# A fused state-space and ternary feed-forward layer: h turned by DMA, y gated and turned in other places, the first batch's side work moved

## The chip, the cores and the metric

The kernel runs on one core of a Trainium2 chip. The metric is the device time of one execution in microseconds. Engines are named as in the profile: PE is TensorE's matmul, PEld its weight load, DVE is VectorE, ACT ScalarE, POOL GpSimd, SP SyncE, which here issues every DMA.

## What is computed

Input x is 4 batches of 512 tokens of 256 channels. After a layer norm without weights, two branches read the same xn, and the output is x + s * silu(g).

```
proj = xn @ in_proj_w.T                       # gate 512, xBC 768, dt 64
xBC  = silu(causal 4-tap convolution(xBC))    # x 512, B 128, C 128
y    = ssd(x * softplus(dt), dt * A, B, C) + D * x        # 64 heads of 8, state 128
hg   = y * silu(gate)
s    = (hg * rsqrt(mean(hg^2) + eps) * norm_w) @ out_proj_w.T

gu   = xn @ ternary(w_gate_up).T              # 2 x 1024
h    = silu(gate) * up
hn   = h * rsqrt(mean(h^2) + eps)
g    = hn @ ternary(w_proj).T                 # 256
out  = x + s * silu(g)
```

## The kernel before

The 2048 tokens are cut into 16 tiles of 128 tokens, four to a batch. A preamble turns and projects batch 0, quantises the feed-forward weights and prepares the decays. Then each engine runs its own hand-written `sequence(b)` of four tiles, with semaphores between them, so the order of work on an engine is the order of the source.

One tile t (i is its number in the batch) on TensorE: `gate_up` (line 439) makes gate and up of 512 hidden columns in two banks, in two halves q 0 and 1. `prepare` makes C by B of the next tile. `carry` puts the incoming state into the scan's bank. `turn_h(t-1)` (line 479) turns the normed h of the tile before in eight 128x128 transposes into banks 4 and 5. `stage` 0 to 4 (line 456) are the five products of the scan, out of vt; between them VectorE scales the bank (`scale`, line 1064). `ffn_down(t-1)` (line 487) is the second feed-forward product in 16 matmuls, of h in two float16 parts, hhiT and hloT. `turn_y(t-1)` turns the gated y after stage 2, `fold` makes the tile's own state, `mamba_down(t-1)` the output projection at the end. In between, `side(b, i, j)` holds the next batch's front work (projections of the gate and of the convolution's channels, transposes, exponents of the decays), at the places that the table FRONT (line 83) gives. In batch 0 its parts turn_x, dt and gate are left out (EARLY), since the preamble has done them for batch 1. DT_AT (line 89) places the twelve VectorE steps of softplus (`dt_step`, line 993).

The h path of a tile: VectorE multiplies silu(gate) by up (`half`, line 1083). ScalarE sums squares (`norm_h`), POOL takes the power -0.5 (line 871), ScalarE scales h into hn in float32 (`scale_h`, line 738). In the next tile TensorE turns hn; ScalarE copies the banks into hhiT (float16) and VectorE subtracts that for hloT (`split_h`, lines 743 and 1088).

The y path: VectorE adds the scan to y (`add_y`, line 1069) late in the tile. POOL gates it at the start of the next tile (`gate_y`, line 890), ahead of `pre`, ScalarE norms and copies it (`norm_y`, `turn_y`).

The scan's operand: VectorE and ScalarE fill home (`home_x`, `home_g`). SP (`spread_rows`, line 338) waits until all pieces of the round before have landed, writes home to scratch in DRAM, waits for that, and issues 15 reads of rows of scratch into vt. VectorE (`pre`, line 1044; `mask`, line 1058) and POOL (`pre`, line 876) multiply vt by decays and masks. After that SP stores the output of tile t-1.

VectorE's tile: home_x of the next tile, half 0, scale 0, split_h, scale 1, split_h, skip (line 1035), half 1, scale 2, mask, scale 3, side work, new_state, add_y, more side work, pre and mask for the next tile, mamba_out.

The queue of SP that the change touches:

```
            for t in range(TILES):
                if t < TILES - 1:
                    spread_rows(t + 1, (t + 1) % TPB)
                if t > 0:
                    store(t - 1)
```

Of the kernel before, what the change touches and what calls it, by code (L numbers as in the profile page):

```python
# [90 lines left out]

def parts_of(b, i, j):

    if b + 1 < BATCH:
        yield from ((b + 1, part, k) for part, k in FRONT.get((i, j), []) if b > 0 or part not in EARLY)
    if b + 2 < BATCH:
        yield from ((b + 2, part, k) for part, k in FRONT.get((i - TPB, j), []))
# [8 lines left out]
def before(kind, i):  # L106

    return sum(part == kind for (tile, _), parts in FRONT.items() if 0 <= tile < i for part, _ in parts)
# [8 lines left out]
EARLY = "turn_x", "dt", "gate"  # L117
# [50 lines left out]
def build(nc, x_in, wi_in, wo_in, wf_in, cw_in, cb_in, dtb_in, alog_in, d_in, nw_in, const_in, scr, out):  # L168
    with ExitStack() as ctx:
# [27 lines left out]
        def segm(k):  # L197
# [44 lines left out]
        h, hn = hh[:, 0, :], hh[:, 1, :]  # L242
# [26 lines left out]
            gu_ps ffn_silu ffn_h h_sumsq h_var h_rstd h_norm  # L269
            hT_ps hhi_sb hlo_sb ffn_ps ffn_out  # L270
# [33 lines left out]
        def _(sp):  # L304
# [48 lines left out]

            def store(t):
# [14 lines left out]
        def _(pe):  # L369
# [109 lines left out]
            def turn_h(t):  # L479
                pe.wait_ge(s["h_norm"], t + 1)  # L480
                for g in range(2):
                    for j in range(4):
                        c = 4 * g + j
                        last = nc.tensor.transpose(TB[g][:, P * j:P * (j + 1)], hn[:, P * c:P * (c + 1)], ident)
                    last.then_inc(s["hT_ps"], 1)

            def ffn_down(t):
                n = 0
                for g in range(2):
                    pe.wait_ge(s["hlo_sb"], 2 * t + g + 1)  # L490
                    for c in range(4 * g, 4 * g + 4):
                        for half in (hhiT, hloT):
                            last = mm(OB[:, 0:DM], half[:, P * c:P * (c + 1)],  # L493
                                      wq[:, KT * 2 * HALVES + c // 2, DM * (c % 2):DM * (c % 2 + 1)],
                                      start=n == 0, stop=n == 2 * HT - 1)
                            n += 1
# [47 lines left out]
            def sequence(b):  # L544
                more = b < BATCH - 1
                for i in range(TPB):
# [6 lines left out]
                    elif more:  # L553
                        pe.wait_ge(s["conv_d"], (b + 1) * NCH + before("conv", i))
                        pe.wait_ge(s["gate_silu"], (b + 1) * TPB + before("gate", i))
                    gate_up(b, i, 0)
# [703 lines left out]
```

## Time and profile before

| | |
|---|---|
| time, median of 3 runs | 437.42 us (436.64 to 438.21) |
| the profiled execution | 436.27 us, span 434.5 us |
| mean TensorE clock granted | 0.973 of full speed |
| busy: PE, DVE, ACT, POOL | 362.2, 311.1, 222.6, 170.9 us |
| preamble, up to the first gate/up product of the tiles | 77.0 us |
| tiles t0 to t15 | 77.0 to 423.0 us |
| after the last tile | 11.5 us |

The profiled execution lies 1.8 us above its span and 1.15 us below the median. A busy share is an average over stages with different limits, and matmuls are pipelined, so the starts of successive matmuls say more than their durations.

### The profile page before, as it was taken

What the parts mean: (1) busy time and instruction counts of PE and PEld (TensorE: products, weight loads), DVE (VectorE), ACT (ScalarE), POOL (GpSimd) and SP (SyncE); (2) the same over time, 40 slices, a digit from 0 to 9 for tenths busy, and PEclk for the clock granted to TensorE, in tenths of its full rate; (3) what the DMA queues carried; (4) which work ended last, traced back from release to release, by engine and by line L of the source; (5) the groups of instructions that cost most, each with busy time, mean ns of one, the idle gap of its engine ahead of it and who ended that gap; (6) DMA issues with size and microseconds to landing.
All of it is one profiled execution on the core that took longest, in us unless ns stands there. A gap on an engine that the chain in (4) does not pass through costs nothing.

```text
span 434.5 us, 4946 instructions
## 1 busy us (share of the span) xinstructions
PE 362.2 (83%) x1508; PEld 209.5 (48%) x1508; DVE 311.1 (72%) x552; ACT 222.6 (51%) x413; POOL 170.9 (39%) x173
## 2 busy tenths in 40 slices
PE   1989582769939899998989898988989899999994
PEld 1543271225515556544444556545554566555553
DVE  3879999868785783759797783668896737668541
ACT  1688684143413858463434758363534766443442
POOL 1057657334042160606142340607061416366442
PEclk9999979798979999999999999999999999999999
DMA  7631604232314032322314031322323042333400
GB/s 234 203 94 48 195 30 123 85 120 74 113 44 128 25 113 82 100 93 92 103 46 135 26 124 59 119 77 87 108 84 111 32 126 100 131 128 110 138 27 24
DMA packets 22410, 42.25 MB, mean 97 GB/s; under 512 B 4208, under 2 KB 8944, under 8 KB 22256
## 3 DMA queue, kind: packets, MB, share of 16 engines
q1 hardware_dynamic: 22384, 41.94, 29.7%
q8 instruction: 12, 0.20, 0.2%
q14 instruction: 14, 0.11, 0.1%
HBM read 34.59 MB, written 7.34 MB: 97 GB/s over the span
## 4 chain that ended last, share of the span: by engine, by line
PE 48%; DVE 32%; issue 9%; ACT 8%; DMA 1%; POOL 0%; POOLq 0%; DVEq 0%; ACTq 0%
PE bank L466 14%; PE bank L446 8%; PE bank L397 8%; DVE ca L1022 5%; DVE bank L1067 4%; DVE vt L1062 3%; PE bank L509 3%; PE bank L431 3%; PE bank L493 3%; DVE hh L1086 2%; DVE vt L1166 2%; PE bank L476 2%; PE bank L391 2%; PE bank L384 2%; ACT ca L675 2%
## 5 line engine op out<-in xcount | busy, mean ns | idle before, releaser
L466 PE MATMUL bank<-vt 128*128 128x512 f32 x160 | 83.2, 618 | 19.8 <-DVE bank L1067 12.6
L1022 DVE SCALAR_TENSOR_TENSOR ca<-bank,convw,ca 128x511 f32<-128x511 f32 (+2 forms) x72 | 53.8, 748 | 23.3 <-ACT ca L675 21.3
L675 ACT ACTIVATE tf<-bank 128x512 f32<-128x512 f32 x32 | 19.1, 597 | 82.7 <-PE bank L446 82.7
L1067 DVE TENSOR_TENSOR bank<-bank,expo 128x512 f32<-128x512 f32 x60 | 41.7, 695 | 25.4 <-PE bank L466 25.4
L882 POOL TENSOR_TENSOR vt<-vt,expo 128x512 f32<-128x512 f32 x48 | 51.5, 1093 | 7.4 <-DMA vt<-scr 7.4
L446 PE MATMUL bank<-wq,xhi 128*128 128x512 bf16 x128 | 40.4, 399 | 15.0 <-DVE wq L1174 6.9
L899 POOL TENSOR_TENSOR xall<-xall,fout 128x256 f32<-128x256 f32 x16 | 16.5, 1031 | 91.6 <-DVE fout L1097 91.6
L871 POOL TENSOR_TENSOR hr<-hv,mhalf 128x1 f32<-128x1 f32 x16 | 8.6, 538 | 104.8 <-ACT hv L675 104.8
L466 PEld LDWEIGHTS bank<-vt 128*128 128x128 f32 x160 | 28.2, 193 | 43.4 <-issue 28.9
L397 PE MATMUL bank<-xnT,wi 128*128 128x512 f32 x96 | 45.5, 596 | 1.4 <-DVE ca L1022 0.9
L446 PE MATMUL bank<-wq,xlo 128*128 128x512 bf16 x128 | 40.7, 402 | 0.0
L675 ACT ACTIVATE ca<-bank,convb,convw 128x512 f32<-128x512 f32 x24 | 18.7, 778 | 37.4 <-PE bank L397 37.4
L391 PE MATMUL bank<-wi,xnT 128*128 128x512 f32 x64 | 31.7, 630 | 0.9 <-ACT sgate L675 0.9
L509 PE MATMUL bank<-wo,hgT 128*128 128x256 f32 x128 | 30.3, 380 | 1.5 <-ACT hgT L675 1.5
L1086 DVE TENSOR_TENSOR hh<-tf,bank 128x512 f32<-128x512 f32 x32 | 21.9, 683 | 12.8 <-ACT tf L675 12.6
L446 PEld LDWEIGHTS bank<-wq,xhi 128*128 128x128 f16 x128 | 12.4, 101 | 37.7 <-issue 17.2
L431 PE MATMUL bank<-da_all,cst 128*128 128x256 f32 x88 | 22.1, 390 | 9.4 <-ACT xnat L675 4.8
L397 PEld LDWEIGHTS bank<-xnT,wi 128*128 128x128 f32 x96 | 17.9, 190 | 24.6 <-issue 20.4
L493 PE MATMUL bank<-wq,hhiT 128*128 128x256 bf16 x128 | 28.8, 273 | 1.1 <-DVE hloT L1090 1.1
L493 PE MATMUL bank<-wq,hloT 128*128 128x256 bf16 x128 | 28.8, 272 | 0.0
L509 PEld LDWEIGHTS bank<-wo,hgT 128*128 128x128 f32 x128 | 24.0, 190 | 8.6 <-issue 6.0
L675 ACT ACT_TABLE_LOAD x20 | 25.7, 1283 | 1.1 <-PEq L1249 0.7
(101 smaller groups left out, 708.9 us busy)
## 6 DMA issues: line engine op xcount, KB each, us to landing
scr<-home SPq DMA_DIRECT2D x16, 320.0 KB, 2.2
vt<-scr SPq DMA_DIRECT2D x16, 250.0 KB
vt<-scr SPq DMA_DIRECT2D x16, 220.0 KB
vt<-scr SPq DMA_DIRECT2D x32, 100.0 KB
vt<-scr SPq DMA_DIRECT2D x16, 200.0 KB
hh<-in_wf SPq DMA_DIRECT2D x6, 512.0 KB, 3.8
vt<-scr SPq DMA_DIRECT2D x16, 187.5 KB
vt<-scr SPq DMA_DIRECT2D x32, 75.0 KB
```

What stands on the lines that cost most here:

```text
L391: last = mm(dst[:], xnT[:, bb % 2, k, P * i:P * (i + 1)], wi[:, k, 0:DIN], start=k == 0, stop=k == KT - 1)
L397: last = mm(dst[:], wi[:, k, DIN + P * c:DIN + P * (c + 1)], xnT[:, bb % 2, k, :], start=k == 0, stop=k == KT - 1)
L431: last = mm(TB[r % 2][:, n:n + TPB * HEADS], segm(k), da, start=True, stop=True)
L446: last = mm(dst[:], tokens(half, k, (b % 2) * SEQ + P * i, P), wq[:, 2 * HALVES * k + c0 + q, :], start=n == 0, stop=n == 2 * KT - 1)
L466: last = mm(SCAN[i % 2][:], vt[:, i % 2, k, DIN:VCOLS], vt[:, i % 2, k, 0:DIN], start=i == 0 and k == 0, stop=k != 3, skip_group_check=True)
L493: last = mm(OB[:, 0:DM], half[:, P * c:P * (c + 1)], wq[:, KT * 2 * HALVES + c // 2, DM * (c % 2):DM * (c % 2 + 1)], start=n == 0, stop=n ...
L509: last = mm(MB[:, 0:DM], hgT[:, P * c:P * (c + 1)], wo[:, c, :], start=c == 0, stop=c == DIN // P - 1)
L675: nc.scalar.activation(out_ap, in_ap, func, **kw).then_inc(s[name], 1)
L882: tt(v, v, decay((b % 2) * TPB + i, k), ALU.mult).then_inc(s["pre_p"], 1)
L1022: stt(ca[:, c % 2, sh:SEQ], src[:, 0:SEQ - sh], convw[:, c, tap:tap + 1], ca[:, c % 2, sh:SEQ], ALU.mult, ALU.add).then_inc(s[name], 1)
L1067: v.tensor_tensor(acc, acc, decay((b % 2) * TPB + i, E_SCALE + k), ALU.mult).then_inc(s["scaled"], 1)
L1086: v.tensor_tensor(h[:, 512 * q:512 * (q + 1)], tf[:, q, :], UB[:], ALU.mult).then_inc(s["ffn_h"], 1)
```

## The change

- TensorE no longer turns h. `scale_h` on ScalarE writes the high float16 part directly, before turning, in place of hn (the same bytes hold both parts); `split_h` on VectorE makes the low part in one pass of 1024 columns, in h's own tile, ahead of pre. SP issues two DMA transposes, SBUF to SBUF, after the 15 reads of the next tile and ahead of the store. `ffn_down` waits for both in one wait (hT_in).
- POOL gates y at the end of its own tile, after the power of h and before join. TensorE turns y(t-1) before stage 0 of tile t, where it turned h; ScalarE norms and copies y there.
- TensorE's `carry` stands before `prepare`; VectorE's scale 0 before half 0.
- In batch 0 the convolutions 0, 1 and 2 of batch 1 and the dt steps have places of their own (FIRST, FIRST_DT).

```diff
+FIRST = {(0, 1): [("conv", 0)], (1, 0): [("conv", 1)], (1, 2): [("conv", 2)]}
+FIRST.update({at: parts for at, parts in FRONT.items() if at[0] >= 2})
+FIRST_DT = {(0, 0): range(0, 2), (0, 3): range(2, 5), (1, 1): range(5, 7), (1, 3): range(7, 9), (2, 0): range(9, 12)}
...
-        h, hn = hh[:, 0, :], hh[:, 1, :]
+        h = hh[:, 0, :]
+        hsplit = hh[:, 1, :].bitcast(F16)
+        hhi, hlo = hsplit[:, 0:HID], hsplit[:, HID:2 * HID]
...
+            def turn_h(t):
+                sp.wait_ge(s["hlo_sb"], t + 1)
+                if t > 0:
+                    sp.wait_ge(s["ffn_ps"], t)
+                for half, turned in ((hhi, hhiT), (hlo, hloT)):
+                    sp.dma_start_transpose(turned[:].rearrange("p (c t) -> p c t", t=P), half)\
+                        .then_inc(s["hT_in"], 16)
...
                     spread_rows(t + 1, (t + 1) % TPB)
+                turn_h(t)
                 if t > 0:
                     store(t - 1)
...
-            def turn_h(t):
-                pe.wait_ge(s["h_norm"], t + 1)
-                for g in range(2):
-                    for j in range(4):
-                        c = 4 * g + j
-                        last = nc.tensor.transpose(TB[g][:, P * j:P * (j + 1)], hn[:, P * c:P * (c + 1)], ident)
-                    last.then_inc(s["hT_ps"], 1)
-
             def ffn_down(t):
-                n = 0
-                for g in range(2):
-                    pe.wait_ge(s["hlo_sb"], 2 * t + g + 1)
-                    for c in range(4 * g, 4 * g + 4):
-                        for half in (hhiT, hloT):
...
+                pe.wait_ge(s["hT_in"], 32 * t + 32)
+                for n in range(2 * HT):
...
                     gate_up(b, i, 0)
+                    if i > 0:
+                        carry(b, i)
...
                     if i < TPB - 1:
                         prepare(b, i + 1)
-                    if i > 0:
-                        carry(b, i)
...
-                        turn_h(t - 1)
+                        turn_y(t - 1)
...
                     side(b, i, 0)
-                    if t > 0:
-                        turn_y(t - 1)
...
-            turn_h(TILES - 1)
...
                 act.wait_ge(s["ffn_h"], t * 2 + 2)
-                run(hn, h, ACT.Square, "h_sumsq", accum_out=hss[:])
+                if t > 0:
+                    act.wait_ge(s["hT_in"], 32 * t)
+                run(hh[:, 1, :], h, ACT.Square, "h_sumsq", accum_out=hss[:])
...
-                run(hn, h, ACT.Copy, "h_norm", scale=hr[:])
-
-            def split_h(t):
-                for g in range(2):
-                    act.wait_ge(s["hT_ps"], t * 2 + g + 1)
-                    run(hhiT[:, 512 * g:512 * (g + 1)], TB[g][:], ACT.Copy, "hhi_sb")
+                run(hhi, h, ACT.Copy, "hhi_sb", scale=hr[:])
...
-                        split_h(t - 1)
+                        norm_y(t - 1)
+                        turn_y(t - 1)
...
-                    if t > 0:
-                        gate_y(t - 1, i - 1, (t - 1) % (2 * TPB))
...
                     rsqrt(hv[:], hr[:], "h_var", "h_rstd", t + 1)
+                    gate_y(t, i, t % (2 * TPB))
                     if t > 0:
                         join(t - 1, i - 1)
...
-            def split_h(t, g):
-                dve.wait_ge(s["hhi_sb"], t * 2 + g + 1)
-                v.tensor_tensor(hloT[:, 512 * g:512 * (g + 1)], TB[g][:], hhiT[:, 512 * g:512 * (g + 1)],
-                                ALU.subtract).then_inc(s["hlo_sb"], 1)
+            def split_h(t):
+                dve.wait_ge(s["hhi_sb"], t + 1)
+                stt(hlo, h, hr[:], hhi, ALU.mult, ALU.subtract).then_inc(s["hlo_sb"], 1)
...
-                    if t > 0:
-                        dve.wait_ge(s["h_norm"], t)
-                    half(b, i, 0)
                     if i > 0:
                         scale(b, i, 0)
                     if t > 0:
-                        split_h(t - 1, 0)
+                        dve.wait_ge(s["hlo_sb"], t)
+                    half(b, i, 0)
                     scale(b, i, 1)
-                    if t > 0:
-                        split_h(t - 1, 1)
...
                     side(b, i, 3)
+                    split_h(t)
                     if ahead:
                         pre(nb, ni)
```

## Rows read from the trace of the kernel before

**Rows 1.** The page, part 4: the chain that ended last, by engine

```profile
PE 48%; DVE 32%; issue 9%; ACT 8%; DMA 1%; POOL 0%; POOLq 0%; DVEq 0%; ACTq 0%
```

**Rows 2.** Windows by tile (t2, t6, t13, t14, tail): length, busy and (count) of each engine

```profile
116.80:150.00 33.20, 25.02 (x94) 13.57 (x93) 25.00 (x45) 14.46 (x28) 9.10 (x10) 0.90 0.22 73
...
219.50:245.80 26.30, 22.61 (x94) 12.83 (x93) 20.74 (x34) 12.98 (x24) 8.84 (x9) 1.00 0.25 80
...
376.10:391.60 15.50, 14.96 (x69) 8.69 (x68) 11.50 (x21) 6.62 (x14) 8.85 (x9) 1.00 0.39 130
391.60:407.50 15.90, 14.98 (x69) 8.70 (x68) 11.41 (x20) 6.62 (x14) 8.89 (x9) 1.00 0.37 120
...
423.00:434.50 11.50, 5.39 (x37) 4.20 (x35) 2.26 (x4) 2.77 (x7) 3.20 (x4) 1.00 0.07 23
```

**Rows 3.** Timeline of SP's queue in batch 3: start, duration, issues

```profile
365.04 0.34 SPq L344 DMA_DIRECT2D scr<-home  x1
...
375.90 0.46 SPq L350 DMA_DIRECT2D vt<-scr  x1
...
381.54 0.34 SPq L344 DMA_DIRECT2D scr<-home  x1
...
399.23 0.34 SPq L344 DMA_DIRECT2D scr<-home  x1
```

**Rows 4.** Timeline of POOL in t15; in brackets idle before, and what ended it

```profile
415.97 1.07 POOL L882 TENSOR_TENSOR vt<-vt,expo 128x512 f32<-128x512 f32 x1 [2.07 <-DMA vt<-scr]
```

**Rows 5.** DMA view: queue with packets and share; issues, KB each, to landing

```profile
q1 hardware_dynamic: 22384, 41.94, 29.7%
...
hh<-in_wf SPq DMA_DIRECT2D x6, 512.0 KB, 3.8
...
out<-xall SPq DMA_DIRECT2D x16, 128.0 KB, 1.7
```

**Rows 6.** Groups by form: busy, mean ns of one, idle before

```profile
L1090 DVE TENSOR_TENSOR hloT<-bank,hhiT 128x512 f16<-128x512 f32 x32 | 21.8, 683 | 0.8 <-ACT hhiT L675 0.5
L892 POOL TENSOR_TENSOR hg<-y,sgate 128x512 f32<-128x512 f32 x16 | 20.2, 1265 | 1.1 <-DVE y L1073 1.1
...
L675 ACT ACTIVATE hhiT<-bank 128x512 f16<-128x512 f32 x32 | 17.3, 592 | 7.8 <-PE bank L484 7.8
...
L1009 DVE SCALAR_TENSOR_TENSOR dacc<-dacc,dw 128x256 f32<-128x256 f32 x16 | 6.8, 424 | 0.4
```

**Rows 7.** Timeline of VectorE and TensorE from the end of t13 into t14

```profile
390.76 0.68 DVE L1051 TENSOR_TENSOR sst<-home,expo 128x512 f32<-128x512 f32 x1
...
394.42 1.04 PE L484 MATMUL bank<-cst,hh 128*128 128x128 f32 x8
...
394.84 0.69 DVE L1067 TENSOR_TENSOR bank<-bank,expo 128x512 f32<-128x512 f32 x1
...
395.68 1.10 PE L466 MATMUL bank<-vt 128*128 128x512 f32 x2 [0.23 <-DVE bank L1067]
...
399.19 0.27 PE L493 MATMUL bank<-wq,hhiT 128*128 128x256 bf16 x1
```

**Rows 8.** Timeline of VectorE in t5, a pass of 0.28 elsewhere

```profile
203.53 0.98 DVE L1041 SCALAR_TENSOR_TENSOR coef<-dt_all,gdiag,dskip 128x64 f32<-128x64 f32 x1
```

**Rows 9.** Timeline of TensorE in t7: the exponents

```profile
257.44 3.42 PE L431 MATMUL bank<-da_all,cst 128*128 128x256 f32 x14 [0.73 <-issue]
```

**Rows 10.** Timeline of VectorE and TensorE from t1 into t2

```profile
115.58 1.75 DVE L1001 RECIPROCAL dneg<-dneg 128x256 f32<-128x256 f32 x1
...
122.61 0.68 DVE L1051 TENSOR_TENSOR sst<-home,expo 128x512 f32<-128x512 f32 x1
...
127.18 2.05 PE L466 MATMUL bank<-vt 128*128 128x512 f32 x2 [6.57 <-DVE bank L1067]
```

**Rows 11.** Timeline of TensorE after t15

```profile
423.04 1.04 PE L484 MATMUL bank<-cst,hh 128*128 128x128 f32 x8
425.15 0.27 PE L493 MATMUL bank<-wq,hhiT 128*128 128x256 bf16 x1 [1.07 <-DVE hloT L1090]
```

More of the change, by code:

```diff
@@ L89, with places @@
 DT_AT = {(1, 0): range(0, 2), (1, 1): range(2, 5), (1, 2): range(5, 9), (1, 3): range(9, 12)}
+FIRST = {(0, 1): [("conv", 0)], (1, 0): [("conv", 1)], (1, 2): [("conv", 2)]}
+FIRST.update({at: parts for at, parts in FRONT.items() if at[0] >= 2})
+FIRST_DT = {(0, 0): range(0, 2), (0, 3): range(2, 5), (1, 1): range(5, 7), (1, 3): range(7, 9), (2, 0): range(9, 12)}
+def places(b):
+    return FRONT if b > 0 else FIRST
 def parts_of(b, i, j):
     if b + 1 < BATCH:
-        yield from ((b + 1, part, k) for part, k in FRONT.get((i, j), []) if b > 0 or part not in EARLY)
+        yield from ((b + 1, part, k) for part, k in places(b).get((i, j), []))
     if b + 2 < BATCH:
@@ L103, in used_before, with before @@
     return [sum(p == kind for p, _ in USES[:max(n, 0)]) for kind in ("conv", "gate")]
-def before(kind, i):
-    return sum(part == kind for (tile, _), parts in FRONT.items() if 0 <= tile < i for part, _ in parts)
+def before(b, kind, i):
+    return sum(part == kind for (tile, _), parts in places(b).items() if 0 <= tile < i for part, _ in parts)
 START = [("turn_x", 0), ("dt", 0), ("gate", 0), ("gate", 1), ("weights", 0), ("gate", 2), ("gate", 3),
@@ L116 @@
          ("decays", 1)]
-EARLY = "turn_x", "dt", "gate"
 WF_IN = "wf_even_in", "wf_odd_in"
@@ L476, in fold @@
                 mm(SCAN[(i + 1) % 2][:], bnat[:, i, :], sst[:], start=True, stop=True).then_inc(s["item_ps"], 1)
-            def turn_h(t):
-                pe.wait_ge(s["h_norm"], t + 1)
-                for g in range(2):
-                    for j in range(4):
-                        c = 4 * g + j
-                        last = nc.tensor.transpose(TB[g][:, P * j:P * (j + 1)], hn[:, P * c:P * (c + 1)], ident)
-                    last.then_inc(s["hT_ps"], 1)
-            def ffn_down(t):
-                n = 0
-                for g in range(2):
-                    pe.wait_ge(s["hlo_sb"], 2 * t + g + 1)
-                    for c in range(4 * g, 4 * g + 4):
-                        for half in (hhiT, hloT):
[L493 to L496, printed above, removed]
+            def ffn_down(t):
+                pe.wait_ge(s["hT_in"], 32 * t + 32)
+                for n in range(2 * HT):
+                    c = n // 2
+                    last = mm(OB[:, 0:DM], (hhiT, hloT)[n % 2][:, P * c:P * (c + 1)],
+                              wq[:, KT * 2 * HALVES + c // 2, DM * (c % 2):DM * (c % 2 + 1)],
+                              start=n == 0, stop=n == 2 * HT - 1)
                 last.then_inc(s["ffn_ps"], 1)
@@ L553, in sequence @@
                     elif more:
[L554 to L555 removed]
+                        pe.wait_ge(s["conv_d"], (b + 1) * NCH + before(b, "conv", i))
+                        pe.wait_ge(s["gate_silu"], (b + 1) * TPB + before(b, "gate", i))
                     gate_up(b, i, 0)
+                    if i > 0:
+                        carry(b, i)
                     if t > 1:
@@ L937, in _ @@
                 sequence(b)
-            gate_y(TILES - 1, TILES - 1, (BATCH - 1) % 2 * TPB + TPB - 1)
             norm_y(TILES - 1, TILES - 1)
@@ L1108, in side @@
                 if b < BATCH - 1:
-                    for step in DT_AT.get((i, j), []):
+                    for step in (DT_AT if b > 0 else FIRST_DT).get((i, j), []):
                         dt_step(b + 1, step)
```

10 lines of the change are left out of this document (2 added, 8 removed).

## The prediction

> Times are in us. Tiles are t0 to t15, four to a batch; a tile begins where TensorE starts its first gate/up product (line 446).
>
> **What bounds the kernel now.** I read the page first, for the shares and the chain that ended last: TensorE 48% of it, VectorE 32%, DMA 1% [rows 1]. Then I cut the span at the tile starts [rows 2]. The reader is to see three regimes. In batch 0 (t0 to t2) VectorE's order of work decides: t2 lasts 33.2 though TensorE is busy 25.0 of it. In batches 1 and 2 TensorE sets most of the pace: in t6 it is busy 22.6 of 26.3. In batch 3, without the next batch's front work, a tile lasts 15.5 or 15.9, of which TensorE is busy 15.0. After t15 a tail of 11.5 runs alone. Last I read the queue of SP and who waits for it. Each tile has 16 issues, home to scratch and scratch to vt in 15 pieces. In batch 3 SP's write of scratch starts at 365.04, 381.54 and 399.23, 16.5 and 17.7 apart: longer than the tile [rows 3]. SP waits there until the last piece of the round before has landed (line 343). So the DMA round is already slower than the tile, and in t15 POOL waits 2.07 for it, until 415.97 [rows 4]. In t13's round the last issue starts at 375.90 and the next write of scratch at 381.54: 5.6, where a small store lands in 1.7 when the queue is free [rows 3, 5]. I read this as a backlog in the queue.
>
> **The change part by part.**
>
> *h on DMA: what goes.* TensorE loses eight 128x128 transposes a tile. One group starts at 394.42; pipelined, it holds the engine 0.87 (eight starts, 0.11 apart) [rows 7]. ScalarE loses two copies hhiT of 0.59, VectorE two subtractions of 0.68 from PSUM [rows 6].
>
> *What VectorE gets back.* One pass of 1024 columns, hlo = h x r - hhi. The nearest row of that form is line 1009: 256 columns in 424 ns; a pass of 512 columns of two operands (line 1090) takes 683 [rows 6]. So 256 columns more cost some 0.26, and 1024 cost 0.42 + 3 x 0.26 = 1.2. Its work is thus what it was (2 x 0.60 at their spacing), but it moves ahead of sst, the two pre and the mask, which the next tile's stage 0 needs. In t13 sst starts at 390.76, right behind add_y, and the scaling that released stage 0 at 394.84 [rows 7]. With 1.2 put in ahead of it, and half 0 (0.6) and the 0.3 that half 0 had waited for ScalarE taken from ahead of it, stage 0 is released 0.3 later. POOL's gate_y (mean 1.27 in rows 6) now starts at the same moment, right after y. Where VectorE and POOL both work in SBUF they hold each other up: the coef pass of 0.28 took 0.98 at 203.53 [rows 6, 8]. I bound this at 0 to 1.1 a tile and take 0.3.
>
> *y earlier.* The four transposes of y (0.43) take the place of h's eight (0.87) before stage 0, mostly where TensorE waited for VectorE anyway (0.23 in t14, rows 7), and leave the path after stage 2. Counting both, a tile in batch 3 becomes 15.5 - 0.43 + 0.3 + (0 to 0.6 for POOL): between 15.0 and 16.0. I take 15.4, so 0.4 less over the three tiles whose length counts. In t5 and t6 the same sum gives +0.15 and +0.45 at stage 2; in t7 and t3 VectorE has slack, the idle 0.73 before the exponents (they wait for hgT) disappears [rows 9], and 0.7 and then 0.2 come back. A batch in the middle gains 0.3. At t11 to t12 no layer norm work follows, and 1.5 comes back.
>
> *First batch.* No work disappears. In t1 all twelve dt steps lie ahead of sst, the reciprocal alone 1.75; sst comes at 122.61, and stage 0 of t2 at 127.18, after TensorE has been idle 6.57 [rows 10]. The new places take eight dt steps out of t1 (1.7 for the reciprocal, seven of 0.3 to 0.45, 4.5 in all) and put three taps in (2.3): -2.2. The split adds 1.2; half 0 behind the scaling takes 0.6 off in t1 and again in t2; t0, where taps went out and five dt steps came in, hands on 0.5. -2.2 + 1.2 - 1.2 - 0.5 = -2.7, of which the taps of the convolution moved to t1, waiting for ScalarE, give 0.3 back: -2.4. t2 takes the three last dt steps (1.35) while TensorE works. Ends 0 and -4.
>
> *Sum of the compute engines, without DMA.* -2.4 (batch 0), -0.3 and -0.3 (batches 1, 2), -1.5 (into t12), -0.4 in batch 3: t15 would end 4.9 earlier.
>
> *What the transposes cost.* Two a tile, 256 KB each, on SP's queue. No row shows one. Bounds: from below a plain transfer of 512 KB in one piece, 3.8 from issue to landing [rows 5], of which about 2.1 is movement once the 1.7 of the smallest store is taken off. From above: q1's 22384 packets filled 29.7% of 16 engines' 434.5, that is 92 ns each [rows 5]; as 256-byte rows each transpose would be 64 packets an engine, 5.9, the pair 11.8. I take 2.7 of queue time and 4.5 to landing, near the lower end, since the size is the same and only the pieces are smaller. In batches 0 to 2 that is hidden: h is split some 0.7 after the tile's start, and line 493 starts at 7.6 after it (t14: 399.19) [rows 7], so 6.5 of cover. If the cover goes, ffn_down stalls by the difference, and everything behind it on TensorE.
>
> The Trainium skill (Advanced Engine Details and Errata, X-Bar Transpose (TRN2)) states that such transposes are as fast as regular DMAs; by that the pair would take 2 of queue time, and the sum below would be 2 less. No row here shows it.
>
> *In batch 3 the cover goes.* The transposes of tile t are issued behind the 15 pieces for t+1, whose last pieces land 17 after their write of scratch. The write of scratch for t15 starts behind two more pairs. Before: v4 of t15 lands at 415.97. Now: that less 3.8 (the first write of scratch in t12 is that much earlier) plus 2 x 0.9 (the part of a pair's 2.7 that the wait for the pieces, 1.8 of latency, does not cover) = 414.0. The pair of t14 lands behind it at 414.0 - 1.0 + 2.7 = 415.7, and ffn_down in t15 starts there instead of 415.10. Behind it come 1.75 + 0.86 + 1.0 + 1.72 + 1.73 = 7.1, TensorE's work of t15, so t15 ends at 422.8, against 423.04 [rows 11]. The 4.9 are nearly gone: the DMA round has taken them.
>
> *Tail.* Before: from t15's end at 423.04 to ffn_down at 425.15, 2.1 [rows 11]. Now split 0.5 after the end, then 4.5 for the pair: 5.0, with nothing beside it. +2.9. The 9.35 from 425.15 to the end stay.
>
> *Sum.* Span 434.5 - 0.2 + 2.9 = 437.2. The profiled run took 436.27, the median is 437.42, 1.15 more. So 437.4 + 2.7 = **440.1**.
>
> **The rivals.**
>
> A, faster. The transposes are not held behind the pieces, because the backlog sits on few of the engines or is only latency, and they land in 3.5. Then t15 ends 4.9 earlier, the tail costs 1.9: 434.4; with batch 0's upper end 432.8. For it: mean DMA share is 0.39 at most in batch 3 [rows 2], so most engines are idle. Against it: SP's wait of 5.6 after its last issue [rows 3]. The point that decides: a pair's landing in t15 before about 410.
>
> B, same. Queue time 2 and landing 4: 1.4 less in the DMA round, 0.5 less in the tail, 438.
>
> C, slower. VectorE's front of the tile pays 1.1 instead of 0.3 for POOL in each of 15 tiles (+12), or the pair needs 6: 450.
>
> D, much slower. Each 128x128 block is paid for by its packets, 11.8 a pair. Then a middle tile stalls 14 + 0.7 - 7.3 = 7.4, twelve times 89; batch 3's DMA round becomes 28.8 instead of 15.5, 40; the tail 12: about 575. For it only the upper bound in rows 5. The Trainium skill (VectorE: DVE Perf Modes, The three transpose paths) gives 1309 ns for a block on DMA against 390 on TensorE and advises TensorE where PSUM will do; sixteen blocks one by one would be 21 a tile.
>
> E, the change's batch 0 part does nothing, as VectorE's sum of work there is unchanged: +2.4 in batch 0, but the DMA round then starts later too: 442.5. It lies in the forecast's range.
>
> **How the numbers follow.** Forecast (with E) 0.46, own range 438.8 to 447; A 0.24; B 0.14; C 0.10; D 0.06. The range reaches from 432.5 to 455 and leaves out D and the ends of A and C. A measurement can tell about 0.3% (1.3) from no change: faster, below 436.1, is A, 0.24; same is B, 0.14; slower is the rest, 0.62.
>
> **What would show it.** In the changed profile: stage 0 of t2 near 124.6 instead of 127.18; idle ahead of ffn_down, named DMA hhiT or hloT, in t13 to t15 of 1 to 3 each, none in batches 1 and 2; starts of t4 and t8 2 to 3 earlier; t15's end within 1 of 423; ffn_down in the tail 5 after t15's end. Landing of a transpose above 6, or an idle ahead of ffn_down in t5, makes C or D. No wait for hT in batch 3 makes A. If t2's stage 0 has not moved, the sum of batch 0 was wrong.

## The result, and the profile after

The change makes the kernel slower: 451.20 us (median of 4 runs, 449.93 to 452.15) against 437.05 (436.64 to 438.21) for the kernel before beside it, a ratio of 1.0316 (95% interval 1.0294 to 1.0337). The forecast had the sign, not the size: +2.7 where +14.1 was measured. The profiled execution's span went from 434.5 to 449.7, +15.2.

Times are in us. First the tile starts, from the same cut of the span as in [rows 2]:

| stretch | before | after | difference | forecast |
|---|---|---|---|---|
| up to t0 | 77.0 | 77.5 | +0.5 | 0 |
| t0 to t3 (batch 0) | 95.5 | 95.8 | +0.3 | -2.4 |
| t4 to t11 (batches 1, 2) | 189.8 | 192.4 | +2.6 | -2.1 |
| t12 to t14 | 45.2 | 49.4 | +4.2 | with t15: |
| t15 | 15.5 | 16.8 | +1.3 | +4.3 |
| tail | 11.5 | 17.7 | +6.2 | +2.9 |

The windows of the changed kernel for t2, t6, t13, t14 and the tail, in the columns of [rows 2]; the third column from the right is the granted clock, where 1.00 is 2.4 GHz and a share of a stretch at 1.2 GHz lowers the mean:

```profile
123.20:152.60 29.40, 24.69 (x83) 13.46 (x84) 22.01 (x38) 13.38 (x23) 8.57 (x9) 0.88 0.37 99
220.40:249.10 28.70, 23.19 (x83) 12.35 (x84) 22.40 (x37) 12.17 (x22) 8.57 (x9) 0.94 0.33 93
381.10:397.50 16.40, 14.31 (x60) 7.85 (x61) 12.45 (x20) 5.54 (x12) 9.88 (x10) 1.00 0.68 151
397.50:415.20 17.70, 14.18 (x60) 7.76 (x61) 12.20 (x20) 5.54 (x12) 9.89 (x10) 1.00 0.67 152
432.00:449.70 17.70, 8.22 (x29) 5.58 (x28) 1.19 (x3) 1.68 (x5) 3.38 (x4) 0.71 0.20 44
```

TensorE has h's eight transposes less in t6 and is yet busy longer there than before (23.19 against 22.61 in [rows 2]): part of t6 runs at half clock, where the row of before has 1.00. So does half the tail. In t13 and t14 the clock is full, TensorE is busy less than before, and the tile is still longer.

The page after, its chain by engine, the queue of the transfers and the landings, against [rows 1, 5]:

```profile
PE 41%; DVE 28%; issue 9%; SPq 9%; ACT 7%; DMA 4%; POOL 1%; POOLq 0%; DVEq 0%; ACTq 0%
...
q1 hardware_dynamic: 56176, 50.33, 41.6%
...
hhiT<-hh SPq DMA_TRANSPOSE x16, 3.2
hloT<-hh SPq DMA_TRANSPOSE x16, 3.1
```

SP's queue and DMA, 1% together before, now hold 13% of the chain. The transposes added 33792 packets and 11.9 points of the queue's time: (0.416 x 449.7 - 0.297 x 434.5) x 16 / 33792 is 27 ns for each, not the 92 ns of a packet before.

Who waited for whom, in us in total, number of times, longest; then the forms by line against [rows 6]:

```profile
PE bank L486 <- DVE bank L1065: 27.1, 10, 8.1
...
L503 PE MATMUL bank<-wq,hhiT 128*128 128x256 bf16 x128 | 30.3, 281 | 8.2 <-DMA hloT<-hh 8.2
L892 POOL TENSOR_TENSOR hg<-y,sgate 128x512 f32<-128x512 f32 x16 | 24.5, 1532 | 21.2 <-DVE y L1071 21.2
L1088 DVE SCALAR_TENSOR_TENSOR hh<-hh,hr 128x1024 f16<-128x1024 f32 x16 | 21.2, 1327 | 3.3 <-ACT hh L681 3.3
L1049 DVE TENSOR_TENSOR sst<-home,expo 128x512 f32<-128x512 f32 x12 | 12.1, 1010 | 0.0
```

On average the split costs 1.33 (forecast 1.2), gate_y 1.53 instead of 1.27, sst 1.01 where it took 0.68. The timeline from t13 into t14, against [rows 7], shows where the means come from:

```profile
395.79 0.69 DVE L1071 TENSOR_TENSOR y<-bank,y 128x512 f32<-128x512 f32 x1 [1.36 <-PE bank L486]
396.39 1.27 DVE L1088 SCALAR_TENSOR_TENSOR hh<-hh,hr 128x1024 f16<-128x1024 f32 x1
396.56 2.24 POOL L892 TENSOR_TENSOR hg<-y,sgate 128x512 f32<-128x512 f32 x1 [2.56 <-DVE y L1071]
397.59 1.75 DVE L1049 TENSOR_TENSOR sst<-home,expo 128x512 f32<-128x512 f32 x1
...
401.80 0.69 DVE L1065 TENSOR_TENSOR bank<-bank,expo 128x512 f32<-128x512 f32 x1
402.63 1.10 PE L486 MATMUL bank<-vt 128*128 128x512 f32 x2 [1.99 <-DVE bank L1065]
...
407.77 0.27 PE L503 MATMUL bank<-wq,hhiT 128*128 128x256 bf16 x1 [1.46 <-DMA hloT<-hh]
```

POOL's pass starts beside the split and needs 0.97 more than alone; sst starts beside POOL's pass and needs 1.07 more. One engine waits out the other, each in turn. The Trainium skill (SBUF — State Buffer, SBUF: two separate sides) says that these two engines lock a shared pair of ports for a whole instruction where VectorE's pass has two inputs in SBUF, as these have, and the loser blocks; both surpluses agree with that. From add_y to the scaling that releases stage 0 it is 6.01 here; before it was 4.69.

The two don't meet in every tile. In the trace of the changed kernel a pass of VectorE that overlaps gate_y takes 0.95 to 1.08 more than the shortest pass of its kind in six places: on a dt step in t0, ahead of t6 and ahead of t10, on sst into t13 and into t14, and on pre in t15, 6.1 in all. In the other tiles no pass that overlaps it is held up. The four dt steps ahead of t6, before and after:

```profile
217.13 1.79 DVE L1009 SCALAR_TENSOR_TENSOR dacc<-dacc,dw 128x256 f32<-128x256 f32 x4
...
218.26 2.74 DVE L1007 SCALAR_TENSOR_TENSOR dacc<-dacc,dw 128x256 f32<-128x256 f32 x4
218.43 1.38 POOL L892 TENSOR_TENSOR hg<-y,sgate 128x512 f32<-128x512 f32 x1 [1.78 <-DVE y L1071]
```

Stage 0 in t6, the first product behind it, then ffn_down in t15 and in the tail (before in [rows 11]) and mamba_down in the tail:

```profile
227.47 1.84 PE L486 MATMUL bank<-vt 128*128 128x512 f32 x2 [3.84 <-DVE bank L1065]
229.10 1.06 PE L466 MATMUL bank<-wq,xhi 128*128 128x512 bf16 x2
...
424.70 0.28 PE L503 MATMUL bank<-wq,hhiT 128*128 128x256 bf16 x1 [1.89 <-DMA hloT<-hh]
436.89 0.37 PE L503 MATMUL bank<-wq,hhiT 128*128 128x256 bf16 x1 [4.85 <-DMA hloT<-hh]
442.36 3.75 PE L518 MATMUL bank<-wo,hgT 128*128 128x256 f32 x8 [1.04 <-ACT hgT L681]
```

After an idle 3.84, a pair of products takes 1.06 where it takes 0.59 at full clock; after the idle 4.85 in the tail, ffn_down's sixteen products take 3.4 and mamba_down 3.75 (before, at full clock, 1.75 and 1.97).

### The profile page after: what moved, and what is told of

Read it like the earlier page. It is cut to its first block, busy times and chain, and to the rows that moved or that the text cites. A ratio compares the mean times of both kernels' runs of the same rounds, so it can differ in the third digit from the quotient of the medians.

```text
span 449.7 us, 4679 instructions
## 1 busy us (share of the span) xinstructions
PE 353.9 (79%) x1362; PEld 198.8 (44%) x1380; DVE 311.5 (69%) x536; ACT 206.4 (46%) x381; POOL 175.9 (39%) x173
## 4 chain that ended last, share of the span: by engine, by line
PE 41%; DVE 28%; issue 9%; SPq 9%; ACT 7%; DMA 4%; POOL 1%; POOLq 0%; DVEq 0%; ACTq 0%
PE bank L486 11%; PE bank L466 7%; PE bank L417 7%; DVE ca L1020 6%; SPq L361 6%; PE bank L503 5%; PE bank L451 3%; DVE hh L1088 3%; SPq L370 3%; DVE vt L1160 2%; DMA hloT<-hh 2%; DVE home L1030 2%; DVE vt L1054 2%; DVE sst L1049 2%; PE bank L411 2%
## 5 line engine op out<-in xcount | busy, mean ns | idle before, releaser
L486 PE MATMUL bank<-vt 128*128 128x512 f32 x160 | 84.8, 629 | 34.0 <-DVE bank L1065 27.1
L466 PE MATMUL bank<-wq,xhi 128*128 128x512 bf16 x112 | 38.1, 413 | 17.5 <-issue 7.9
L466 PE MATMUL bank<-wq,xlo 128*128 128x512 bf16 x128 | 41.8, 411 | 0.0
L503 PE MATMUL bank<-wq,hhiT 128*128 128x256 bf16 x128 | 30.3, 281 | 8.2 <-DMA hloT<-hh 8.2
L518 PE MATMUL bank<-wo,hgT 128*128 128x256 f32 x128 | 33.7, 411 | 1.0 <-ACT hgT L681 1.0
L892 POOL TENSOR_TENSOR hg<-y,sgate 128x512 f32<-128x512 f32 x16 | 24.5, 1532 | 21.2 <-DVE y L1071 21.2
L466 PEld LDWEIGHTS bank<-wq,xhi 128*128 128x128 f16 x128 | 12.8, 106 | 40.9 <-issue 17.1
L503 PE MATMUL bank<-wq,hloT 128*128 128x256 bf16 x128 | 30.4, 282 | 0.0
L518 PEld LDWEIGHTS bank<-wo,hgT 128*128 128x128 f32 x128 | 26.0, 206 | 9.1 <-issue 5.7
```

The lines of the kernel that those rows point to most:

```text
L466: last = mm(dst[:], tokens(half, k, (b % 2) * SEQ + P * i, P), wq[:, 2 * HALVES * k + c0 + q, :], start=n == 0, stop=n == 2 * KT - 1)
L486: last = mm(SCAN[i % 2][:], vt[:, i % 2, k, DIN:VCOLS], vt[:, i % 2, k, 0:DIN], start=i == 0 and k == 0, stop=k != 3, skip_group_check=True)
L503: last = mm(OB[:, 0:DM], (hhiT, hloT)[n % 2][:, P * c:P * (c + 1)], wq[:, KT * 2 * HALVES + c // 2, DM * (c % 2):DM * (c % 2 + 1)], start= ...
L518: last = mm(MB[:, 0:DM], hgT[:, P * c:P * (c + 1)], wo[:, c, :], start=c == 0, stop=c == DIN // P - 1)
```

## The experiments

Each kernel starts from the changed one unless it says "before". Ratios are to the kernel before, with their 95% interval.

**Without the transposes.**

```diff
-    sp.dma_start_transpose(turned[:].rearrange(...), half).then_inc(s["hT_in"], 16)   # both halves
-    pe.wait_ge(s["hT_in"], 32 * t + 32)
+    pe.wait_ge(s["hlo_sb"], t + 1)                  # ffn_down then reads hhi, hlo
```

> Leaves work out: h is not turned at all, ffn_down reads the unturned hhi and hlo as its weights (same shapes, so the same time on TensorE), and no transpose is issued. Theory 1, the DMA transposes are most of the loss: in the changed kernel's trace ffn_down waits 1.46, 1.89 and 4.85 us for them, and the tail then runs at the lower clock (3.5 us more); without them 451.2 - 11.7 = 439 to 440 us, and an end of t15 near 428.5. Theory 2, the order on VectorE (split_h and POOL's gate_y ahead of stage 0) is most of it: at least 444 us, since stage 0 keeps its wait of 1.6 to 3.8 us in t5, t6, t13, t14. If my forecast's sum of the compute engines held, 431 us.

Measured 442.52 (four executions, 440.91 to 447.03), ratio 1.0147 (1.0084 to 1.021), between the two theories. The transposes cost 8.7, and nearly all of it behind t15's start, which hardly moved (414.4 against 415.2). The rest, 5.9 over the kernel before beside it, is the engines' own order and the half clock that comes with it (0.93 in t4, 0.94 in t6 and t10, 0.90 in t13), where the forecast had -4.9.

**Plain copies in place of the transposes.**

```diff
-    sp.dma_start_transpose(turned[:].rearrange("p (c t) -> p c t", t=P), half)
+    sp.dma_start(turned[:], half)
```

> Leaves work out: each transpose is a plain copy of the same 256 KB from hhi to hhiT and from hlo to hloT, so h is not turned. If a transpose costs the queue what a plain copy costs, this takes 450 to 451 us, as the changed kernel. If the transposing itself is dear (SP's issue of 1.3 us against 0.34 for a plain one, landing 3.2 us against about 2.2), the waits in t14 and t15 go and the tail is 1.5 to 2 us shorter: 445 to 447 us.

Measured 449.84, ratio 1.0304 (1.0263 to 1.0344), an interval that overlaps the changed kernel's. The wait ahead of ffn_down in the tail falls from 4.85 to 3.42; in t14 and t15 it stays (1.82 and 1.87 for 1.46 and 1.89). It is the round trip that costs, and little of it is the turning.

**The parts, alone or taken back.** First only h's part, then only the first batch's places on the kernel before, then only the earlier gating on the kernel before.

```diff
# n5: y's part and the first batch's places undone
-                        turn_y(t - 1)          # before stage 0
+                        turn_y(t - 1)          # behind stage 2
-    return FRONT if b > 0 else FIRST
+    return FRONT                               # without turn_x, dt, gate in batch 0
```

> The part on h alone: y is gated by POOL at the start of the next tile and turned after stage 2, and batch 0's side work has its old places. Theory 2a, POOL's gate_y beside split_h is what VectorE pays: sst, which takes up to 1.75 us in the changed kernel, is back at 0.68, about 1 us a tile in t12 to t14 and less elsewhere, and with 0.43 a tile lost on TensorE it is 447 to 449 us. Theory 2b, split_h's place alone pays for it, POOL does nothing: 451 to 453 us.

Measured 463.43, ratio 1.0604 (1.0577 to 1.0631), mean clock 0.921: outside both expectations, and the run that changed the theory. Twelve more than the whole change. t4 to t11 take 200.6. The timeline of t5 (stage 0, then the four pairs of gate/up):

```profile
207.71 1.22 PE L486 MATMUL bank<-vt 128*128 128x512 f32 x2 [2.02 <-DVE bank L1068]
208.73 1.06 PE L466 MATMUL bank<-wq,xhi 128*128 128x512 bf16 x2
209.58 1.06 PE L466 MATMUL bank<-wq,xlo 128*128 128x512 bf16 x2
210.44 1.06 PE L466 MATMUL bank<-wq,xhi 128*128 128x512 bf16 x2
211.29 0.93 PE L466 MATMUL bank<-wq,xlo 128*128 128x512 bf16 x2
```

An idle of 2.02 stands where h's eight transposes stood on TensorE, and what follows runs at half clock. The transposes had filled a part of a gap in which TensorE waited for VectorE anyway. In the kernel before, stage 0 of t5 waited 0.54 behind them and the clock stayed full. n9 tests whether they kept it up.

> The kernel before with batch 0's side work in the new places, nothing else. My forecast gave this part -2.4 us: 434.7 us. Rival, from the changed kernel's trace: the dt steps moved into t0 run beside POOL's work (dw 1.38 us instead of 0.42, the next 1.05 instead of 0.29), and stage 0 of t2 came 1.6 us later, not 2.6 earlier, though part of that is split_h's 1.28: then -1 to +0.5 us, 436 to 437.5 us.

```diff
# n3, on the kernel before
+FIRST = {(0, 1): [("conv", 0)], (1, 0): [("conv", 1)], (1, 2): [("conv", 2)]}   # and FIRST_DT, as in the change
```

Measured 436.59, ratio 0.9981 (0.9963 to 1.0): -0.6 or nothing, where -2.4 was forecast for batch 0.

> The kernel before with y gated by POOL at the end of its own tile, nothing else. If POOL's gate_y holds VectorE up there, sst or pre takes 1.1 us more in each tile where they follow add_y directly, and stage 0, which waits for VectorE in t5, t6 and t12 to t15, comes up to 1 us later: +3 to +5 us, 440 to 442 us. If it does not, the same as before, 437 us.

```diff
# n4, on the kernel before
     rsqrt(hv[:], hr[:], "h_var", "h_rstd", t + 1)
+    gate_y(t, i, t % (2 * TPB))                # with a wait for hgT_sb
```

Measured 439.59, ratio 1.0042 (1.0012 to 1.0072): +1.8, between the two expectations. Its ten executions differ in the clock: three at a mean of 0.971 to 0.973 took 435.8 to 437.1, the kernel before's time, and seven at 0.953 to 0.965 took 438.9 to 441.8. In the profiled one (0.953) t10 ran at 0.94 and took 28.0 instead of 26.3. So the gating at the end of the tile costs little by itself; most of the +1.8 goes with a lower clock.

**Where VectorE and POOL meet.** n6 puts the split behind the next tile's scalings and mask, n7 gate_y behind POOL's join, n12 gate_y behind VectorE's mask.

```diff
# n6
-                    split_h(t)
                     if ahead:
                         pre(nb, ni)
                         mask(t + 1, ni, range(2))
+                    split_h(t)
# n7
-                    gate_y(t, i, t % (2 * TPB))
                     if t > 0:
                         join(t - 1, i - 1)
+                    gate_y(t, i, t % (2 * TPB))
# n12, in gate_y
+                if t < TILES - 1:
+                    pool.wait_ge(s["v_mask"], 2 * t + 3)
```

> The changed kernel with split_h behind pre and the mask of the next tile instead of ahead of them. Theory 2, split_h's place ahead of what stage 0 needs: stage 0 needs pre, mask, home_x and the scaling, all but the first two still behind split_h, so little is gained on VectorE (0 to 1 us in all), and the transposes are issued 2 us later: 451 to 455 us. If instead what counts is that sst collides with gate_y, the collision is the same and only its place differs: 451 us.

> The changed kernel with gate_y behind join on POOL, so at the start of the next tile. Theory 2a, the collision of gate_y with split_h, sst and pre costs about 1 us a tile in batch 3 and t0: sst back at 0.7 us, stage 0 in t13 and t14 released 1 us earlier, unless the turn of y then waits for gate_y (it ends about 3.5 us after the tile's start, where TensorE wants it at 2.8): 447 to 449 us. Theory 2b, the collision costs nothing: 451 to 453 us.

> The changed kernel with y's gating on POOL held until VectorE has finished the next tile's scalings and mask, so that the two no longer run beside each other. Theory (contention between the two engines holds up stage 0): sst goes back from 1.0 to 0.7 us and stage 0 comes about 1 us earlier in the tiles that it bounds, 15 x 0.5 to 1: 438 to 445. Rival (y's early turn then waits for POOL instead, as when the gating was put behind the join): 451 to 460.

n6: 451.04, ratio 1.0322 (1.029 to 1.0354), no change. VectorE is held up by gate_y as before (7.1 in all), in batch 3 on pre in place of sst, as the second expectation had it. n7: 474.19, ratio 1.0848 (1.0816 to 1.088), mean clock 0.909, outside both expectations. n12: 461.04, ratio 1.0552 (1.0521 to 1.0583), just above the rival's range. In n12 sst was back at 0.68, yet y's four transposes, ahead of stage 0, then waited for POOL. The group of these transposes in n7:

```profile
L512 PE MATMUL bank<-cst,hg 128*128 128x128 f32 x64 | 13.3, 345 | 42.4 <-POOL hg L892 42.4
```

42.4 in 14 waits, up to 5.3 each, and behind nine of them products run at half clock (not behind the three of 0.59, nor in t14 and t15 behind 2.45 and 1.78). The collision is thus real but it is the cheaper choice: the change's early turn of y needs gate_y at the end of its tile.

**Idle work in the gap.** n9 is n5, n13 the changed kernel, each with eight transposes of the identity that nobody reads, ahead of stage 0.

```diff
+                        for j in range(8):
+                            nc.tensor.transpose(TB[1][:, P * (j % 4):P * (j % 4 + 1)], ident, ident)
```

> The kernel in which only h is turned by DMA (463.4 us) with eight 128x128 float32 transposes of the identity on TensorE, whose result nobody reads, at the place where h's eight transposes stood, ahead of the scan's stage 0. Theory (the granted clock): that place is a gap of some 2 us without work on TensorE, after which the clock was seen at half and the following gate/up's first half took 3.4 us instead of 1.7; with the gap filled the clock stays at full and the time falls by at least half of the 463.4 - 437 that this kernel lost, to 450 or less. Rival (what was lost comes from the engines' order alone, the clock follows it): eight transposes of about 0.13 us are added at stage 0 in 15 tiles, hidden or not, so the time stays between 463 and 463 + 16 = 479.

> The changed kernel with the same eight idle transposes ahead of y's early turn. Theory of the clock: the half clock of t6, t8 and t10 (0.93 to 0.94) goes, which is worth up to the 2 to 3 us lost in each, 446 to 449. Rival (VectorE sets stage 0, the clock is no part of it): TensorE waits there for VectorE for 1 to 4 us in most tiles, so the eight transposes are covered and the time stays at 451, or rises by what isn't covered, 451 to 456.

n9: 455.94, ratio 1.0425 (1.0398 to 1.0452): -7.5, short of the 450 expected, but far outside the rival, which could only add. What still parts n9 from the kernel before (18.8) was not taken apart. n13: 446.21, ratio 1.0207 (1.0185 to 1.023): **-5.0 by doing more work**. The same place in t6 of n13:

```profile
227.52 1.10 PE L486 MATMUL bank<-vt 128*128 128x512 f32 x2 [2.97 <-DVE bank L1067]
228.46 0.59 PE L466 MATMUL bank<-wq,xhi 128*128 128x512 bf16 x2
```

Stage 0 starts at the same place of the tile within 0.2 (7.25 behind its start, 7.03 in the changed kernel), the idle is 0.87 shorter by what was put into it, and the pair behind it takes 0.59 again. The clock of all tiles from t3 on is 1.00; t4 to t11 take 188.8 instead of 192.4, 1.0 less than before the change.

The idle work does not hold the clock every time. The same place in the profiled execution of n15 (below), with the same idle work and the same wait:

```profile
226.02 1.84 PE L486 MATMUL bank<-vt 128*128 128x512 f32 x2 [2.98 <-DVE bank L1068]
227.65 1.06 PE L466 MATMUL bank<-wq,xhi 128*128 128x512 bf16 x2
```

In the profiled executions of the changed kernel, n1, n2, n6 and n8, without idle work, t6 and t10 have a clock of 0.94 or less in all ten cases. In those of n13 to n16, n18 and n20, with it, they have 1.00 in five of twelve, and such a tile takes 27.2 where it took 28.5 or more. t8 is at 1.00 in all six of these runs, and at 0.93 in four of the five without. What decides between the cases with the same wait was not found.

**The tail.** n8 turns and projects the last y before ffn_down; n15 does that with the idle work.

```diff
-            ffn_down(TILES - 1)
             turn_y(TILES - 1)
             mamba_down(TILES - 1)
+            ffn_down(TILES - 1)                # ScalarE's steps in the same order
```

> The changed kernel with y's turn and output projection of the last tile ahead of ffn_down, so that they lie beside the landing of the last two transposes. If the tail's loss is that nothing lies beside the transposes and that TensorE then runs at the lower clock (ffn_down 3.4 us, mamba_down 3.7 us where the kernel before had 1.75 and 1.97), the tail shortens from 17.7 to 12 to 13 us: 446 us. If the landing alone sets it, 1.5 us at most: 449.7 us.

> The changed kernel with the idle transposes and with y turned and projected ahead of ffn_down in the tail. Theory (clock and tail are separate shares): 451.2 - 5.0 - 4.7 = 441.5. Rival (both shares are the tail's clock, which the idle transposes already gave back): 444 to 446.

n8: 446.5, ratio 1.0219 (1.0196 to 1.0242), -4.7. n15: 441.35, ratio 1.0109 (1.0087 to 1.0131), against 441.5 expected. The wait for the last pair now has mamba_down beside it, and what follows it runs at full clock (ffn_down 1.75, mamba_down 1.97 in both); the two shares add.

**What is left in batch 3.** t12 to t14 take 49.6 in n13, 4.4 more than before, at full clock. All of these have n13's idle work: n14 gates only a quarter of y's columns, n16 is n6's order, n18 has no transposes, n20 is n16 and n18 together.

```diff
# n14
-                tt(hg[:], y[:, i % 2, :], at_tile(sgate, gates), ALU.mult)
+                tt(hg[:, 0:P], y[:, i % 2, 0:P], at_tile(sgate, gates)[:, 0:P], ALU.mult)
```

> The changed kernel with the eight idle transposes, and y's gating on POOL over 128 of its 512 columns only (the other columns of the gated y stay zero, so this part of the output is left out). Theory (the two engines beside each other hold up VectorE, sst 1.01 instead of 0.68 us, split 1.33 instead of 1.27, gating itself 1.53): stage 0 comes 0.5 to 1.1 earlier in some 12 tiles, and tiles 12 to 14, 49.6 us long, come back to 46 to 47: 446.2 - 6 to 12 = 434 to 440. Rival (the split's place sets stage 0, the gating's length doesn't matter): 49 or more in these three tiles and 444 to 446 in all.

> The changed kernel with the idle transposes and with the split of h behind the next tile's scalings and mask on VectorE. Theory (the split's 1.3 us stand in front of what releases stage 0, and at a full clock taking them out counts): stage 0 comes up to 1.3 earlier in tiles that it bounds, tiles 12 to 14 take 46 to 47 instead of 49.6 unless the transposes, issued later, hold up ffn_down; 438 to 443 in all. Rival (the split in front is hidden behind the gating on POOL or given back as a later transpose): 445 to 448.

> The changed kernel with the eight idle transposes on TensorE, and without the two DMA transposes: ffn_down reads the unturned halves of h (its part of the output is left out). Theory (with the clock at full, what remains in batch 3 is the wait for the transposes ahead of ffn_down and its followers): tiles 12 to 14 take 46 to 47 instead of 49.6, tile 15 and the tail 6 to 8 less than 33.1, so 446.2 - 9 to 11 = 435 to 437, the kernel before's time. Rival (VectorE's order alone holds up batch 3): 49 or more in tiles 12 to 14, and 439 to 441.

> The changed kernel with the eight idle transposes, without the two DMA transposes (ffn_down reads the unturned halves of h, so its part of the output is left out) and with the split of h behind the next tile's scalings and mask. Theory (two limits behind one another: VectorE's front of the tile, and the transposes' landing; each alone hides the other): tiles 12 to 14 take 45.5 to 47 instead of 49.6, with both gone, and the whole 434.5 to 436.5. Rival (the 3.3 us that stay without the transposes are not the split's place, but POOL's gating beside the front of the tile, or y's early turn): 48 or more in tiles 12 to 14 and 437.6 or more in all.

| kernel | time | ratio (95%) | t12 to t14 |
|---|---|---|---|
| n13 | 446.21 | 1.0207 (1.0185 to 1.023) | 49.6 |
| n14, quarter of the gating | 444.85 | 1.0198 (1.0176 to 1.0221) | 48.9 |
| n16, split late | 447.42 | 1.0265 (1.02 to 1.0329) | 48.3 |
| n18, no transposes | 437.56 | 1.0011 (0.9987 to 1.0034) | 48.6 |
| n20, n16 and n18 | 435.92 | 0.9997 (0.9972 to 1.0021) | 46.8 |

n14 missed its theory (434 to 440). The theory counted on some 12 tiles, and gate_y meets VectorE in six places. There its surplus on VectorE fell from 6.1 to 1.2, and stage 0 of t6 comes 6.44 behind the tile's start instead of 7.25; but t6 and t10 of this profiled execution run at 0.94. In batch 3 POOL's quarter pass still took 1.43, because it waited out the split, and the time that came free was eaten by the wait ahead of ffn_down, in t13, t14 and t15:

```profile
384.62 0.27 PE L503 MATMUL bank<-wq,hhiT 128*128 128x256 bf16 x1 [0.84 <-DMA hloT<-hh]
...
401.89 0.27 PE L503 MATMUL bank<-wq,hhiT 128*128 128x256 bf16 x1 [1.83 <-DMA hloT<-hh]
...
419.91 0.28 PE L503 MATMUL bank<-wq,hhiT 128*128 128x256 bf16 x1 [3.34 <-DMA hloT<-hh]
```

In n13 these were 0.23, 1.50 and 2.42. Its ratio is 0.0009 below n13's and the intervals overlap, so that it gained anything in the whole is not shown. n16 missed too: 1.3 less in these tiles, lost again behind them. n18 came to 437.56, just above its theory (435 to 437), but t12 to t14 stayed near the rival's 49. n20 landed in its theory's range in both numbers. So in t12 to t14 the split's place is worth 1.3, the transposes 1.0, the two together 2.8; 1.6 stay with POOL's pass and y's early turn, which were not taken apart further. The profiled executions of n18 and n20 (spans of 441.2 and 437.3) lie above their medians, with half-clock stretches in t2, t6 and t10 of n18 and in t2 and t10 of n20; t12 to t14 are at 1.00 in both. In n18 t15 and the tail took 25.7, 7.4 less than in n13: there lies most of the 8.6 that the transposes cost.

**A version faster than both, by 0.7 and 1.1% against the kernel before.** It starts from the kernel before: h stays on TensorE, the first batch's places are the new ones, and only the last tile's y is gated ahead of the join and turned ahead of ffn_down, into a PSUM bank of the finished scan (n10). n19 adds 48 idle transposes in t1.

```diff
# n10
+                    if t == TILES - 1:
+                        gate_y(t, i, (BATCH - 1) % 2 * TPB + TPB - 1)
                     if t > 0:
                         join(t - 1, i - 1)
+            turn_y(TILES - 1)                  # into SCAN[1]
             ffn_down(TILES - 1)
-            turn_y(TILES - 1)
# n19, before stage 0
+                        if t == 1:
+                            for j in range(48):
+                                nc.tensor.transpose(TB[1][:, P * (j % 4):P * (j % 4 + 1)], ident, ident)
```

> The kernel before with the changed places of the first batch's front work, and the last tile's y gated by POOL ahead of the join, turned by TensorE ahead of ffn_down and copied by ScalarE ahead of ffn_out; everything else as before. Theory: the places are worth 0.6 as measured, and in the tail the last tile's gating, four transposes and copy leave the path between ffn_down and mamba_down, which is then 427 + 1.9: about 1.5 less, so 435 (434.4 to 435.6). Rival (POOL's gating collides with the last mamba_out and split, or the clock falls in the tail): 436.5 to 438.

> The kernel with h turned on TensorE, the changed places of the first batch and the last tile's y ahead (434.0 us), with 48 idle transposes in tile 1 ahead of the scan's stage 0, where TensorE waits 7.1 us for VectorE and then runs 105.7 to 110.4 at half clock. Theory of the clock: at full clock these take 2 us less, of which 1 to 2 reach the end of the tile: 432 to 433. Rival (VectorE sets tile 1, a faster TensorE only waits more): 434 and no difference.

n10: 433.96, ratio 0.993 (0.9906 to 0.9955), a little below its expected 434.4 to 435.6. n19: 432.74, ratio 0.9888 (0.9867 to 0.9908), -4.7 against the kernel before. t1's stage 0 and first pair, in n10:

```profile
105.73 2.05 PE L476 MATMUL bank<-vt 128*128 128x512 f32 x2 [7.09 <-DVE bank L1081]
107.57 1.06 PE L456 MATMUL bank<-wq,xhi 128*128 128x512 bf16 x2
```

and in n19, with the idle work in front:

```profile
97.79 5.40 PE L585 MATMUL bank<-cst 128*128 128x128 f32 x48
...
105.95 1.10 PE L476 MATMUL bank<-vt 128*128 128x512 f32 x2 [1.88 <-DVE bank L1084]
106.88 0.59 PE L456 MATMUL bank<-wq,xhi 128*128 128x512 bf16 x2
```

t1 takes 27.3 instead of 29.7, at a clock of 1.00 instead of 0.89.

## Why the prediction was right in sign and wrong in size

The miss in the span is 12.5: 3.2 up to t4 (0.5 of it ahead of t0), 4.7 in batches 1 and 2, 1.2 in batch 3, 3.3 in the tail.

- **"TensorE loses eight 128x128 transposes": the step that failed.** It counted TensorE's freed 0.87 a tile as time without a price, since TensorE waits there for VectorE. What it left out is the granted clock. [Rows 2] showed it at 1.00 in t6, t13 and t14, and it was not asked what kept it there: in t6 the wait behind h's transposes was 1.42; without them, and with the split and the collision ahead of the scaling, it became 3.84. n9 and n13 show that work in this gap gives time back: 5.0 of the 14.1, of which t4 to t11 have 3.7 in the profiled executions. With the clock back, these tiles gained 1.0 against the kernel before, where the forecast had 2.1: in them the engines' order had the sign that was forecast and half the size. The half clock of the tail comes on top (see below: 3.5), so that 7.2 of the miss of 12.5 are half clock in these traces.
- **POOL beside VectorE, "0 to 1.1 a tile, I take 0.3": near in the sum, wrong in its place.** Over the kernel gate_y held up VectorE by 6.1, where 15 tiles of 0.3 are 4.5. But it fell on six places with about 1.0 each, of which three lie in batch 3. From t13 into t14 stage 0 was released 1.3 later counted from add_y, where the forecast had 0.6, 0.3 for the split and 0.3 for POOL. Not all of this reaches the time: the median fell by 1.4 when n14 took 4.9 of it away, which the ratios don't bear out as more than noise, and n6 and n16, which only move the split, gained nothing.
- **First batch, -2.4: wrong.** n3 measured it alone: -0.6, if anything. Stage 0 of t2, forecast at 124.6, came at 128.75. Batch 0 took 98.5 in n5, which has neither the places nor y's early turn, and 95.8 in the change; how these 2.7 split between the two was not tried.
- **What the transposes cost: right in an empty queue.** Taken: 2.7 of queue and 4.5 to landing for a pair. Measured: the first lands 3.2 and the second 3.1 after its issue (medians), and the second is issued 1.3 after the first, so 4.5 for the pair (in the tail issued at 432.34, ffn_down at 436.89). Behind the pieces of vt it was more: in t15 the pair issued at 418.18 let ffn_down go at 424.70, 6.5. Whether another queue than SP's would have spared that was not tried. The 11.8 of rival D was far off, and so was its price for a block: sixteen blocks take 4.5, so the 1309 ns that the Trainium skill (VectorE: DVE Perf Modes, The three transpose paths) gives for one is no price for a block within one transfer. What the Trainium skill says in another place (Advanced Engine Details and Errata, X-Bar Transpose (TRN2)), as fast as regular DMAs, holds here within 1.4 of the kernel's time (n2).
- **Batch 3, "the DMA round has taken them": right in part.** Waits ahead of ffn_down came where they were forecast, in t14, t15 and the tail, none in batches 1 and 2 (t13 had none either). t12 to t15 lost 5.5, forecast 4.3. But the 4.9 that the round was to eat had not been gained: without the transposes (n1) t15 started at 414.4 all the same. The round is a second limit close behind the first, which n14 shows, since what was gained went into that wait.
- **Tail, +2.9: half of it, for want of the same term.** ffn_down starts 4.9 after t15's end; the forecast said 5.0 in place of 2.1. "The 9.35 from 425.15 to the end stay" failed: they became 12.8, because after an idle 4.85 TensorE runs at half clock, with no price for it in the sum. n8 shows what the order costs, 4.7, this half clock included.

Rival C came nearest with 450, and that is luck, for its reasons don't carry it: the contention held up VectorE by about 1.0 in six places, not in each of 15 tiles, and the pair needed 6 only in batch 3, where it held up ffn_down by 1.46 and 1.89. The causes in the order of what undoing them gave: the transposes' round trip 8.7, the idle work ahead of stage 0 5.0, the tail's order 4.7. The first overlaps with the third, for both count the wait in the tail and the half clock behind it. n18 removes the transposes and has the idle work: 437.56, the kernel before's time.

## What to carry to other kernels

Before taking work off TensorE, look at what stands in its gaps: work that ends inside a wait costs nothing on the path and can hold the granted clock for what follows. If it must go, price the following stretch at half clock from a row that shows it, or leave idle products in its place, and look at more than one execution, for here they held the clock only in a part of the cases. A DMA round trip of 4.5 is hidden in a steady tile and bare in the tail, so put independent work between issue and use there. And where VectorE and POOL start on the same event, count the later pass as starting after the earlier one has ended.

## What the runs showed of the hardware

- Eight products a tile without use made a kernel 5.0 faster (n13), and 48 of them in t1 took n10 from 433.96 to 432.74 (n19; t1 alone 2.4 shorter).
- The clock fell behind a wait of 2.02 (n5, t5) and of 3.84 (after, t6), and did not behind 1.99 in t14; at 1.14 (n9, t5) and 2.97 (n13, t6), with eight idle products ahead of them, it stayed, and behind 2.98 with the same products (n15 and n16, t6) it fell. Neither the length of the wait nor the idle products alone say it.
- A POOL pass over 128 columns took 1.43 beside the split and 0.45 to 0.57 away from it (n14), where 512 columns alone take 1.27: who comes second waits for the whole instruction of the first.
- The issue of one 256 KB transpose holds SP for 1.3, that of a plain copy of the same size 0.47 to 0.67 (n2), that of a write of scratch 0.34. In batch 3 the issue of the second transpose took 3.2 to 3.6 (384.15, 401.93, 419.50); the plain copies in the same place of n2 took 0.60, so it is not the place in the queue alone.
